# A state-space scan recast: blocks of 31 tokens by 64 channels, with the products by B and C as matmuls

**Trace summary.** The page is one execution under the profiler, slowest core; times in us unless marked ns, Lnnn a source line. Parts: engine busy times, 40 slices in busy tenths (PEclk is TensorE's granted clock), DMA queues, the critical chain, the costliest instruction groups (busy, mean ns, idle before and its releaser), DMA issues. The chain is left out here.

```text
span 10995.6 us, 128981 instructions
## 1 busy us (share of the span) xinstructions
PE 7540.7 (69%) x39616; PEld 2675.6 (24%) x39616; DVE 9823.6 (89%) x9038; ACT 3973.8 (36%) x5300; POOL 6670.2 (61%) x2281
## 2 busy tenths in 40 slices
PE   4666666666666666666666666666666666669888
PEld 1111111111111111111111111111111111136666
DVE  7999999999999999999999999999999999965555
ACT  2333333333333333333333333333333333323333
POOL 5666666666666666666666666666666666642223
PEclk8778877777777777777777777777777777766666
DMA  1000010000001000000100011000110001000000
GB/s 31 24 23 23 24 27 23 23 24 23 23 24 27 23 23 24 23 23 24 27 24 24 23 25 27 23 23 23 25 26 24 24 25 29 24 19 5 6 7 6
DMA packets 189367, 245.58 MB, mean 22 GB/s; under 512 B 61080, under 2 KB 177333, under 8 KB 177589
## 3 DMA queue, kind: packets, MB, share of 16 engines
q1 hardware_dynamic: 188974, 241.48, 8.8%
HBM read 161.83 MB, written 79.53 MB: 22 GB/s over the span
## 5 line engine op out<-in xcount | busy, mean ns | idle before, releaser
L490 POOL TENSOR_TENSOR hc<-hst,proj_c 128x1488 f32<-128x1488 f32 x1792 | 5962.4, 3327 | 3386.0 <-PE psY L391 3274.7
L443 DVE TENSOR_TENSOR_SCAN hst<-psA,dBx 128x744 f32<-128x744 f32 x3584 | 6072.4, 1694 | 11.6 <-ACT psA L420 10.8
L420 ACT ACTIVATE psA<-psA 128x744 f32<-128x744 f32 x3584 | 2772.3, 775 | 6062.9 <-PE psA L377 6061.2
L377 PE MATMUL psA<-rhs,w_a 128*128 128x372 bf16 (+2 forms) x10752 | 2248.4, 330 | 2528.5 <-DVE hst L443 2520.2
L464 DVE TENSOR_TENSOR dBx<-psX,proj_b 128x744 f32<-128x744 f32 x3584 | 3275.9, 914 | 524.9 <-PE psX L367 338.3
L367 PE MATMUL psX<-rhs,w_dx 128*128 128x372 bf16 x7168 | 2212.1, 399 | 687.9 <-DVE dBx L464 645.2
L377 PEld LDWEIGHTS psA<-rhs,w_a 128*128 128x128 bf16 x10752 | 939.8, 112 | 4507.4 <-DVE hst L443 4063.3
L391 PE MATMUL psY<-hc,sel 128*32 128x372 f32 x14336 | 2024.6, 646 | 5.4 <-POOL hc L490 5.4
L367 PEld LDWEIGHTS psX<-rhs,w_dx 128*128 128x128 bf16 x7168 | 462.9, 103 | 2871.0 <-DVE dBx L464 2115.2
L935 POOL TENSOR_TENSOR f_acc<-f_acc,f_scaled 93x512 f32<-93x512 f32 x240 | 319.5, 1331 | 678.4 <-DVE f_scaled L900 676.3
L900 DVE TENSOR_TENSOR f_scaled<-f_pF,f_gates 93x512 f32<-93x512 f32 x256 | 173.9, 684 | 452.4 <-PE f_pF L736 449.9
(11 more groups left out here) (130 smaller groups left out, 2633.5 us busy)
## 6 DMA issues: line engine op xcount, KB each, us to landing
rhs<-parts_dram_dram SPq DMA_DIRECT2D x1792, 69.8 KB
parts_dram_dram<-parts SPq DMA_DIRECT2D x896, 69.8 KB, 2.1
xin<-in_x_dram SPq DMA_DIRECT2D x64, 186.0 KB, 2.6
x_dram<-yt SPq DMA_DIRECT2D x96, 93.0 KB, 2.4
xin<-x_dram SPq DMA_DIRECT2D x48, 186.0 KB, 2.7
rhs<-in_reset_rows_dram SPq DMA_DIRECT2D x448, 11.6 KB
y_dram<-yt SPq DMA_DIRECT2D x16, 186.0 KB, 2.2
f_feat<-y_dram SPq DMA_DIRECT2D x16, 186.0 KB, 4.7
```

The source lines that it names most:

```text
L377: ins = mm(psA[hf][:, q * N + t0:q * N + t1], w_a[layer][0:KR, e, :, :], rhs[0:KR, c, 2 * hf + q, t0:t1], start=True, stop=True)
L420: nc.scalar.activation(psA[hf][:, 0:2 * N], psA[hf][:, 0:2 * N], ACT.Exp).then_inc(s["exp_done"], 1)
L443: v.tensor_tensor_scan(hst[:, c % 4, 2 * hf:2 * hf + 2, :].rearrange("p e n -> p (e n)"), psA[hf][:, 0:2 * N], dBx[:, i % 4, :, :].rearran ...
L490: nc.gpsimd.tensor_tensor(hc[:, c % 2, :, :], hst[:, c % 4, :, :], bcast_e(proj_c[:, par, :], 4), ALU.mult).then_inc(s["hc_done"], 1)
```

**Starting point.**

| what | value |
|---|---|
| time, median of 3 runs | 11007.33 us (10990.96 to 11022.28) |
| profiled execution, its own time / span | 10997.37 us / 10995.6 us |
| first to last start of a scan | 92.3 to 9768.5 us |
| busy over the span: VectorE, TensorE, GpSimd, ScalarE | 89%, 69%, 61%, 36% |
| 600 to 5600 us: VectorE, TensorE, GpSimd, ScalarE busy | 4685, 3305, 3225, 1833 us |
| granted TensorE clock, 600 to 5600 us | 0.78 |
| granted TensorE clock, 10300 to 10996 us | 0.68 |
| DMA packets, of them under 512 bytes | 189367, 61080 |

**Task.**

```python
def _ssm_layer(x, A_log, Dp, W_dbc, W_dt, b_dt):     # x [b, l, 64], 64 states per channel
    A = -jnp.exp(A_log)
    dbc = jnp.einsum('ble,ce->blc', x, W_dbc)
    delta, Bm, Cm = jnp.split(dbc, [DT_RANK, DT_RANK + N_STATE], axis=-1)
    delta = jax.nn.softplus(jnp.einsum('blr,er->ble', delta, W_dt) + b_dt)
    dA = jnp.exp(delta[..., None] * A)
    dBx = (delta * x)[..., None] * Bm[:, :, None, :]
    _, hs = jax.lax.associative_scan(combine, (dA, dBx), axis=1)   # h = dA * h + dBx along the tokens
    y = jnp.einsum('blen,bln->ble', hs, Cm)
    return y + Dp * x
for i in range(3):
    x = _ssm_layer(x, ...)
    if i < 2:
        x = x[:, :l // 2 * 2].reshape(b, l // 2, 2, d).mean(axis=2)
...
h = h + attention(layernorm(h))
h = h + experts(layernorm(h))
```

**Patch.** The unit of work becomes 186 tokens of two sequences (224 units in the three layers), and a scan covers 32 channels of one block of 31 tokens. Each channel has a 32nd slot in front, with decay 0, into which ScalarE copies the carried state of the block before. The product delta*x*B comes out of one matmul per token (several tokens of one matmul sit on separate rows), the decays from four channels at a time, and the sum over states with C as fp32 matmuls whose weights are the tokens' C values ("mixers"). VectorE does nothing but scans. Softplus becomes a polynomial, on GpSimd, which also splits delta, delta*x and B in bf16 parts. B, delta*x and delta go through DRAM by one queue; the outputs y and the skip term D*x too, and the next layer (or attention) adds them. The diff, cut to its core:

```diff
+RUN = 31
+SLOTS = RUN + 1
+SECT = 3 * RUN
+UNIT = 2 * SECT
+BLOCKS = UNIT // RUN
+HALVES = 2 * BLOCKS
+KROWS = 2 * SPLITS * SPLITS
+EP, QUADS = 4, 16
+AROWS = EP * KROWS
+TP, PIECES = 7, 5
+UROWS = TP * KROWS
+EH = D // 2
+EB = D // 4
+MIX = 4
...
+    dec = sb("dec", [128, 3, EH, SLOTS])
...
+    psD = [ps(f"psD{i}", [128, 2 * BANK]) for i in range(2)]
+    psA = [ps(f"psA{i}", [128, BANK]) for i in range(2)]
...
         @block.sync
...
             def store_parts(g, par):
...
+                for q in range(SPLITS):
+                    sp.dma_start(b_dram[par, 6 * q:6 * q + 6].rearrange("r t s m -> t r (s m)"),
+                                 parts_b[:].rearrange("t b j s c n -> t (b j) (s c n)")).then_inc(s["b_out"], 16)
...
+                for j in range(SPLITS):
                     for b in range(2):
+                        sp.dma_start(d_dram[par, j, :, b].rearrange("q e t -> e q t"),
+                                     parts_d[b:128:2, :, :]).then_inc(s["d_out"], 16)
+                sp.wait_ge(s["u_split"], split)
+                for j in range(SPLITS):
+                    sp.dma_start(u_dram[par, j:KROWS:SPLITS].rearrange("r t s e -> t r (s e)"),
+                                 parts_u[:].rearrange("t q b s e -> t (q b) (s e)")).then_inc(s["u_out"], 16)
...
+            def emit(g, par, before, n1, n2, n3):
+                if n1 is not None:
+                    store_parts(n1, 1 - par)
+                if n3 is not None:
+                    load_x(n3, 1 - par)
+                if n1 is not None:
+                    load_rhs(n1, 1 - par)
+                    store_xd(n1)
                 if before is not None:
+                    store_y(before)
...
         @block.tensor
...
+            def inputs(g, par, i):
...
+                if positive(count(g, HALVES, i - 1)):
+                    pe.wait_ge(s["scan_done"], count(g, HALVES, i - 1))
+                sec, c = blk // 3, blk % 3
+                for m in range(2):
+                    e0 = (2 * h + m) * EB
+                    out = psD[h][:, m * BANK:(m + 1) * BANK].rearrange("p (e t) -> p t e", t=SLOTS)
+                    for q in range(PIECES):
+                        T = TP if q == 0 else TP - 1
+                        ins = mm(out[:, 1 + q:2 + q + PIECES * (T - 1):PIECES, :],
+                                 lhs_b[par][0:KROWS * T, c, q, sec, :],
+                                 rhs_u[par][0:KROWS * T, 0:T, c, q, sec, e0:e0 + EB], start=True, stop=True)
+                ins.then_inc(s["dx_full"], 1)
+
+            def decays(g, par, i):
...
+                for m in range(2):
+                    if positive(count(g, 2 * HALVES, 2 * i + m - 1)):
+                        pe.wait_ge(s["exp_done"], count(g, 2 * HALVES, 2 * i + m - 1))
+                    for r in range(4):
+                        c = 4 * (2 * h + m) + r
+                        ins = mm(psA[m][:, r * EP * RUN:(r + 1) * EP * RUN], w_a[layer][:, c, :],
+                                 rhs_a[par][:, :, c, blk * RUN:(blk + 1) * RUN], start=True, stop=True)
+                    ins.then_inc(s["a_full"], 1)
+
+            def outputs(g, par, blk, part):
...
+                state = hst[:, blk % 3, :, :].rearrange("p (c k) t -> p t k c", k=EP)
+                for r in (2 * part, 2 * part + 1):
+                    for t in range(MIX):
+                        slot = MIX * t + r
+                        ins = mm(psY[32 * t:32 * t + 16, (blk % 3) * 128:(blk % 3 + 1) * 128],
+                                 mix[par][:, blk, t, r, :, :].rearrange("p h m -> p (h m)"),
+                                 state[:, slot:slot + 17:16, :, :], start=r == 0, stop=r == MIX - 1,
+                                 skip_group_check=True)
+                if part == 1:
+                    ins.then_inc(s["mixed"], 1)
+
+            def emit(g, par, before, n1, n2, n3):
+                for i in range(HALVES):
+                    to, j = ahead(g, n1, i, 1)
+                    if to is not None:
+                        inputs(to, par if to is g else 1 - par, j)
+                    to, j = ahead(g, n1, i, 2)
+                    if to is not None:
+                        decays(to, par if to is g else 1 - par, j)
+                    if i >= 2:
+                        outputs(g, par, i // 2 - 1, i % 2)
+                    elif before is not None:
+                        outputs(before, 1 - par, BLOCKS - 1, i)
+                    if n2 is not None:
+                        compact(n2, par, i)
...
         @block.scalar
...
+            def carry(g, par, i):
...
+                act.wait_ge(s["dx_full"], count(g, HALVES, i + 1))
+                if positive(count(g, HALVES, i - 1)):
+                    act.wait_ge(s["scan_done"], count(g, HALVES, i - 1))
...
+                src = zeros[:] if begins else hst[:, (blk - 1) % 3, h * EH:(h + 1) * EH, RUN]
+                dst = psD[h][:].rearrange("p (e t) -> p e t", t=SLOTS)[:, :, 0]
+                a(dst, src, ACT.Copy).then_inc(s["carry_done"], 1)
+
+            def decay(g, i):
+                for m in range(2):
+                    act.wait_ge(s["a_full"], count(g, 2 * HALVES, 2 * i + m + 1))
+                    if m == 0 and positive(count(g, HALVES, i - 2)):
+                        act.wait_ge(s["scan_done"], count(g, HALVES, i - 2))
+                    a(dec[:, i % 3, m * EB:(m + 1) * EB, 1:SLOTS],
+                      psA[m][:, 0:EB * RUN].rearrange("p (e t) -> p e t", t=RUN), ACT.Exp).then_inc(s["exp_done"], 1)
...
         @block.vector
         def _(dve):
             def scan(g, i):
...
+                dve.wait_ge(s["exp_done"], count(g, 2 * HALVES, 2 * i + 2))
+                dve.wait_ge(s["carry_done"], count(g, HALVES, i + 1))
+                nc.vector.tensor_tensor_scan(
+                    hst[:, blk % 3, h * EH:(h + 1) * EH, :].rearrange("p e t -> p (e t)"),
+                    dec[:, i % 3, :, :].rearrange("p e t -> p (e t)"), psD[h][:],
+                    0.0, ALU.mult, ALU.add).then_inc(s["scan_done"], 1)
...
         @block.gpsimd
...
+            def compact(g, par):
+                step_size(g, par)
+                split_d(g)
+                split_b(g)
+                split_u(g)
```

More of the change, by code:

```diff
@@ L43, in sem @@
         return ctx.enter_context(nc.semaphore(name))
[L45 to L51, removed]
+    x0, y_dram, xd_dram = io["x"], [mem[f"y{i}"] for i in range(LAYERS)], [mem[f"xd{i}"] for i in range(LAYERS)]
+    u_dram, b_dram, d_dram = mem["u_parts"], mem["b_parts"], mem["d_parts"]
+    w_a = [sb(f"w_a{i}", [AROWS, QUADS, 2 * NST], BF16) for i in range(LAYERS)]
     w_z = [sb(f"w_z{i}", [128, 128]) for i in range(LAYERS)]
@@ L54, in ssm_stage @@
     w_c = [sb(f"w_c{i}", [128, 128]) for i in range(LAYERS)]
+    bias_dt = sb("bias_dt", [128, LAYERS])
+    ident = sb("ident", [128, 128])
+    perm = sb("perm", [128, 128])
     w_d = [sb(f"w_d{i}", [128, 128]) for i in range(LAYERS)]
[L56 to L61, removed]
+    zeros = sb("zeros", [128, EH])
+    ones = sb("ones", [128, 256])
+    side = sb("side", [128, 2])
+    rhs_a = [sb(f"rhs_a{i}", [AROWS, EP, QUADS, UNIT], BF16) for i in range(2)]
+    rhs_u = [sb(f"rhs_u{i}", [UROWS, TP, 3, PIECES, 2, D], BF16) for i in range(2)]
+    lhs_b = [sb(f"lhs_b{i}", [UROWS, 3, PIECES, 2, 2 * NST], BF16) for i in range(2)]
+    dec = sb("dec", [128, 3, EH, SLOTS])
+    parts_b = sb("parts_b", [SECT, 2, SPLITS, 2, 2, NST], BF16)
+    mix = [sb(f"mix{i}", [128, BLOCKS, MIX, MIX, 2, 2 * MIX]) for i in range(2)]
+    c_pad = [sb(f"c_pad{i}", [128, BLOCKS, SLOTS]) for i in range(2)]
+    psD = [ps(f"psD{i}", [128, 2 * BANK]) for i in range(2)]
+    psA = [ps(f"psA{i}", [128, BANK]) for i in range(2)]
     psY = ps("psY", [128, BANK])
@@ L112, in _ @@
+            sp.wait_ge(s["setup_w"], 16 * LAYERS * EP * SPLITS * SPLITS)
         @block.gpsimd
         def _(pool):
[L114 to L117, removed]
+            p = nc.gpsimd
+            for i in range(2):
+                p.memset(rhs_a[i][:].rearrange("p k c n -> p (k c n)").bitcast(F32), 0.0).then_inc(s["setup_g"], 1)
+                p.memset(rhs_u[i][:].rearrange("p t c q g n -> p (t c q g n)").bitcast(F32),
+                         0.0).then_inc(s["setup_g"], 1)
+                p.memset(mix[i][:], 0.0).then_inc(s["setup_g"], 1)
+                p.memset(c_pad[i][:], 0.0).then_inc(s["setup_g"], 1)
@@ L186, in positive, with units @@
         return not isinstance(v, int) or v > 0
[L188 to L192, removed]
+    def units(eng, emit):
         def nth(n):
@@ L219, in _, with load_x @@
         def _(sp):
-            def load_x(g, par, reader=None):
+            def load_x(g, par):
                 layer, k = g
[L222 to L228, removed]
@@ L239, in load_rhs @@
-            def load_rhs(g, par):
[L240 to L255, removed]
@@ new lines, in load_x @@
+                below = (layer - 1, k * 2)
```

(213 more changed lines are left out.)

461 lines of the change are left out of this document (221 added, 240 removed).

**After the run.** The kernel now needs 4.4% more time.

The changed kernel takes 11499.49 us (median of 4 runs, 11479.5 to 11534.57) against 11014.81 us before on the same chip: ratio 1.0444, 95% interval 1.041 to 1.0478. It is slower by 4.4%. Its profiled execution took 11498.29 us with a span of 11496.2 us. The first scan starts at 133.2 us and the last at 10240.9 us.

The account below looks back on a forecast made before the run. The prediction took TensorE to bound the state-space stage: 2688 scans x 2.75 us = 7.4 ms, plus 1.32 ms of unchanged set-up, attention and experts, about 8.7 ms. It predicted 8700 us, range 7700 to 10000.

Parts of the forecast that it names:

- What VectorE loses: State-space stage: the 914 ns product leaves VectorE; 2688 scans of at most 2.33 us each remain, 6.2 ms.
- What TensorE needs: State-space matmuls: about 2.75 us a scan; 18 short ones 1.6 to 2.2 us, output 0.8 us, projections 0.2 us.
- That TensorE sets the pace: State-space stage: TensorE replaces VectorE as the limit, 2688 x 2.75 = 7.4 ms.
- The price of the transfers: DMA transfers of a unit: some 6,000 packets at 82 ns, 31 us on 16 engines, near TensorE's 33 us.
- The other side that was named: Transfers: small stores and store-then-load chain take 48 us a unit, about 12,100 us; slower by over 0.3% with 0.12.

**Why the prediction was wrong.**

The forecast was 8700 us, with 0.87 on faster; the kernel takes 11,499 us and is slower by 4.4%.

**The main cause.** The stores of B and of delta*x have 93 partitions (tokens), and such a transfer runs on 3 of the 16 DMA engines. Six of them in every unit hold the one queue through which all data of a unit goes. With these stores issued as 80 and 13 partitions, same data and everything else alike, the kernel takes 9,961 us: 1,539 us less, and 1,050 us faster than the kernel before. Issued as 87 and 6 partitions (87 = 3 x 29, again 3 engines) it takes 11,627 us, no gain at all. Between those two runs only the split point differs. With 93 partitions the stores of the parts of B, delta and delta*x and the load of x behind them hold the queue for 25.0 us of a unit of 43.8 us, with 80 and 13 for 12.5 us, with 87 and 6 for 25.9 us. That a store of 93 partitions runs on 3 engines is read from the packet counts: with four of these stores fewer in 222 units the trace has 561 packets fewer a store, 558 rows and 3 more, and the splits add 26 packets a store (80 and 13) and 6 (87 and 6). The rule on the number of engines is in the Trainium skill, "DMA: Bandwidth & Descriptors", section on why a DMA increments its semaphore by 16: one increment from each engine that takes part, and as many engines, up to 16, as divide the outer sizes. The counts agree with it exactly (3 for 93; 16 + 13 for 80 and 13; 3 + 6 for 87 and 6).

**What VectorE loses: right.** The forecast was that 2688 scans of at most 2.33 us remain. They take 2.287 us each, 6,147 us in all.

**What TensorE needs: right in size.** The forecast was 2.75 us a scan. In the changed kernel TensorE was busy 755 us for 273 scans between 3000 and 4000 us, 2.76 us each: 1.02 us for the ten input matmuls, 0.66 us for the eight of the decays, 1.05 us for the eight of the output, and the projections (the groups overlap a little in the record). The first two together, 1.68 us, lie in the 1.6 to 2.2 us of the forecast; the output matmuls were put too low, at 0.8 us.

**That TensorE sets the pace: wrong in the changed kernel.** Leaving out half of the output matmuls gave only 228 us there. With the stores split in 80 and 13 partitions, the same edit gave 876 us (9,961 to 9,085 us), so TensorE is the main limit, as forecast, once the stores run on more engines.

**The price of the transfers: the step that failed.** The forecast took some 6,000 packets a unit at 82 ns, divided by 16 engines: 31 us, just under TensorE's 33 us. The count was near (1,479,200 / 224 = 6,604). But 82 ns was the mean of packets of 1.3 KB; now the engines' share of 30.5% gives 0.305 x 16 x 11,496 us / 1,479,200 = 38 ns a packet, 15.7 us a unit if all 16 engines shared evenly. The unit lasts about 45 us (10,241 - 133 us over 224 units). The error is in the division by 16. A store of B, 558 rows on 3 engines, holds the queue 3.65 us in the median. The three stores of B and three of delta*x of a unit hold it 14.3 us; split in 80 and 13, as twelve issues of the same data, they hold it 6.9 us. The forecast's 31 us is near the 29.2 us that all issues of a unit hold the queue with this split, but by luck: the price of a packet was twice too high, and the queue's own order was not counted. A mean over engines cannot show the fault: a DMA share of 30% looks idle, with three engines as the bottleneck for much of the unit.

**The other side that was named.** The forecast gave 48 us a unit by small stores and the chain from store to load as the strongest way to a slower kernel, at 12,100 us. The outcome is of this kind, in milder form: the units wait for transfers, and one takes 45.1 us against 43.2 us before (9,768.5 - 92.3 us over 224), which is 432 of the 485 us. The reason is another one. The small packets and the chain are all still there with the stores split in 80 and 13, and that kernel is 1,050 us faster than the one before. The chance of 0.12 was low for a case in which the forecast had put the transfers only 2 us a unit under its limit.

**Order of the y stores: not the cause.** ScalarE waits for the y stores at the end of the queue's round, and TensorE waits for ScalarE, which looks like a fault of order. With the y stores issued from ScalarE's own queue ScalarE no longer waits for them, and TensorE's idle time before its output matmuls falls from 2303 to 581 us, yet the kernel still takes 11,253 us: SyncE then waits about 4 us a unit for its own loads to land. The Trainium skill, same page, section "Issuing engines are not separate DMA queues", says that all issuing engines share the same 16 DMA engines; this run agrees, 246 us for a second queue against 1,539 us for stores on more engines.

**What stays open.** With the stores split in 80 and 13, 9,961 us are still 1,260 us above the forecast. There TensorE is busy 869 of 1000 us while the forecast took it as busy all the time. From first to last scan this kernel takes 8,583 us (119.8 to 8702.5 us), 3.2 us a scan instead of 2.75 us, and that accounts for nearly 1,200 us. The queue is not the limit in it: SyncE waits over 5 us a unit for GpSimd's parts of B. Which of the remaining waits between units matters most is not shown, nor what the loads of 18 rows would take on more engines.

**What to carry to other kernels.**

Before pricing transfers by a mean over all DMA engines, look at the outermost size of each one: stores of 93 partitions ran on 3 engines and held the queue twice as long as the same data in pieces of 80 and 13 (14.3 against 6.9 us a unit). When no engine is busy and the DMA share is low, lay out one period of the DMA queue in order of time: a short first issue and long ones behind it (0.24 and 3.65 us here) point to the transfers, not the issuing, as what holds the queue. A wait for a late store in such a queue is a symptom; test it by moving the store before the order of the program is blamed.

**What the hardware showed beyond that.**

TensorE's clock makes a long wait cost a little more. In one unit of the changed kernel TensorE stood idle 9.8 us before its output matmuls. After this pause the granted clock was 0.50 (1.2 of 2.4 GHz) from 3020.4 to 3024.2 us, against 1.00 from 3005 to 3010 us, ahead of it. The same ten input matmuls took 1.86 us instead of 1.03 us. The windows of the changed kernel (stretch, its length, busy us and instructions of PE, PEld, DVE, ACT, POOL, granted clock, DMA share, GB/s):

```profile
3005.00:3010.00 5.00, 5.00 (x72) 3.61 (x70) 4.30 (x3) 2.79 (x7) 4.20 (x8) 1.00 0.57 127
3020.40:3024.20 3.80, 3.80 (x32) 3.21 (x33) 0.00 (x0) 0.00 (x0) 0.00 (x0) 0.50 0.19 49
```

The Trainium skill, "TensorE: Matmul & The Clock Gate", section "What's actually happening", gives 1.2 GHz for an idle array and 2.4 GHz for a busy one; these rows agree. Behind this pause that comes to about 1.3 us: 0.83 us on the inputs and 0.45 us on the decays (1.11 instead of 0.66 us). The same unit has a second such stretch, behind a pause of 3.0 us that ends at 3034.3 us: the clock was 0.54 from 3037.0 to 3038.9 us, and the inputs took 1.83 us. And the busier variants of the changed kernel had the higher mean clock: 0.91 with two of three copies left out and 0.90 with the stores split in 80 and 13 (TensorE 85% busy in both), 0.84 in the changed kernel (75%), 0.80 with half of the output matmuls left out (65%).
